# Rounding FP4 weights: three ScalarE passes and an addition on GpSimd or VectorE, against one ScalarE pass and two fused VectorE operations

## The chip, the cores and the metric

The kernel runs on 8 cores of one Trainium2 chip, as one program in which every core handles 4 of the 32 batch elements. The metric is the device time of the slowest core in microseconds (us). Five engines matter on each core: TensorE (PE in the profile, its weight loads PEld), VectorE (DVE), ScalarE (ACT), GpSimd (POOL) and SyncE (SP), which here issues the DMAs. Each works through its own instruction list in order; they meet through semaphores only.

## The reference, cut to what matters

One layer of cross attention (16 heads of width 16, keys and values both taken from the context) is followed by a feed-forward block whose activations and weights are rounded block by block to the FP4 grid. Only the rounding bears on the change:

```
def fp4_quant_dequant(x):                      # blocks of 16 along the last dim
    scale = max(max(abs(xb)) / 6.0, 1e-12)
    xn = xb / scale
    idx = searchsorted([0.25,0.75,1.25,1.75,2.5,3.5,5.0], abs(xn))
    return GRID[idx] * sign(xn) * scale        # GRID = 0,0.5,1,1.5,2,3,4,6
def fp4_linear(x, w):
    return einsum('bsk,nk->bsn', fp4_quant_dequant(x), fp4_quant_dequant(w))
x = x + relu(attention(layernorm(x), ctx) @ wo.T + wo_b)
n = layernorm(x)
x = x + fp4_linear(silu(fp4_linear(n, w_gate)) * fp4_linear(n, w_up), w_down)
```

Shapes: x 32x100x256, context 32x361x256, w_gate and w_up 704x256, w_down 256x704, all fp32.

## The kernel before, in words

**Attention.** For each of its 4 batch elements (b = 0 to 3) a core splits queries and keys into a high and a low fp16 part, spills both to HBM and loads them back stacked on the partitions. Batch 0 needs no stack for its row maxima; batches 1 to 3 do. For each head h, max_scores(b, h) (lines 1188 to 1214) puts a 100x361 score tile into one of three PSUM banks, ahead of it for b = 1 and 2 a matmul of ones into the same bank (L1204), and DVE's read_max(b, h) (L759) takes its negated row maximum. A bank is written again only when the maximum three heads earlier has been read. The maxima are turned on PE (turn_max), written as a further stacked row, and scores(b, n) (L1237) then makes 12 transposed score tiles that ACT exponentiates (L546), two PSUM banks in turn: scores n waits for exponential n - 2. attend, sum_rows, turn_reciprocals, normalize_att, project and middle finish the batch element.

**Weights.** The three weights are pieces 0, 1, 2 (w_gate, w_up, w_down) of 1536, 1536 and 1408 columns on 128 partitions. For each piece: DVE takes block maxima (L784), POOL scales (L391, L393), DVE inverts (L788), POOL multiplies (w_ratio, L385). Then comes the rounding. ACT's w_magic(i) makes three passes into w_g: Abs times 2^22 (L558), Relu minus LEAST (L561), Identity plus LEAST (L563); together they are max(|ratio| * 2^22, LEAST). w_round(i) adds that to w_raw: for pieces 0 and 1 on POOL (L404), for piece 2 on DVE (L794). w_grid(i) on DVE subtracts (L802), which leaves the rounded value in w_g. POOL multiplies it with the top and the rest of the scale (w_parts, L418, twice), PE transposes both parts in eight steps, turn_weights(i, 0) to (i, 7) (L1081, each with a matmul of ones into the bank ahead of it, L1045), and ACT copies each out of PSUM (w_copy, L568). The activations x and h have long been rounded in the fused way: DVE's round_of (L808) and grid_of (L814) hold the maximum inside.

**Order.** The order of every engine's list is written out by hand (SP from line 292, POOL from 438, ACT from 600, DVE from 876, PE from 1247). The stretches around the change:

- POOL: w_ratio(0), w_scales(1), w_ratio(1), w_round(0), w_split(0), low_keys(2), w_parts(0, 0) and (0, 1), w_round(1), w_split(1), low_keys(3), w_scales(2), w_parts(1, 0) and (1, 1), f_deviations(0), w_ratio(2).
- ACT: high_queries(1), w_magic(0), high_keys(2), high_queries(2), w_magic(1), then the exponentials of batch 0; w_magic(2) stands between exponentials (2, 7) and (2, 8), and high_x(0) comes after (2, 8).
- DVE: read_max(1, 1) to (1, 4), w_grid(0), read_max(1, 5) and on; read_max(2, 6) to (2, 8), w_grid(1), read_max(2, 9), reciprocal_sums(0), read_max(2, 10) to (2, 12), normalize_att(0); f_shifts(1), w_round(2), reciprocal_sums(2), and some steps later w_grid(2).
- PE: fill_turn_bank(30) (thirty matmuls of ones) ahead of max_scores(1, 0); then maxima of batch 1 mixed with scores of batch 0; turn_weights(0, 0), max_scores(1, 13) and (1, 14), a wait for the first w_copy, fill_turn_bank(20), attend(0, 0). Later max_scores(2, 12), turn_reciprocals(0), project(0) and, some steps on, turn_weights(1, 0); in batch 2 project(1), attend(2, 0), turn_weights(1, 4), scores(2, 10) and (2, 11), turn_max(3), which waits for low_x(0).

Of the kernel before, what the change touches and what calls it, by code (L numbers as in the profile page):

```python
# [16 lines left out]
ALU = mybir.AluOpType  # L17
ACT = mybir.ActivationFunctionType
# [7 lines left out]
P = 128  # L26
# [23 lines left out]
PIECES = 3  # L50
# [6 lines left out]
LEAST = 1.25 * ROUND  # L57
# [11 lines left out]
def xattn_ffn(nc, x, keys_t, values, mask, wo_t_in, w_gate, w_up, w_down, key_rows, query_rows, out):  # L69
    stack = ExitStack()  # L70
    with stack:
        def sb(name, shape, dt=F32):
            return stack.enter_context(nc.sbuf_tensor(name, shape, dt))

        def sem(name):
            return stack.enter_context(nc.semaphore(name))
# [6 lines left out]
        neg_half = sb("neg_half", [P, B])  # L83
        eps = sb("eps", [P, B])
        least = sb("least", [P, 1])
        minus_least = sb("minus_least", [P, 1])


        x_in = sb("x_in", [S, B, D])
# [28 lines left out]
        w_raw = [sb(f"w_raw{i}", [P, n]) for i, n in enumerate(w_n)]  # L118
        w_g = [sb(f"w_g{i}", [P, n]) for i, n in enumerate(w_n)]
# [19 lines left out]
        def wide_tiles(what, over):  # L139
# [30 lines left out]
            q_stats q_moments q_eps q_rstd q_shift q_normed q_turned q_high q_low k_high k_low  # L170
            max_ready max_read nm_turned nm_ready16 nm_ready scores_ready probs_ready attended att_copied
            sums_ready sums_recip rec_turned att_normed projected mid_ready f_stats f_moments f_eps f_rstd f_shift
            w_amaxed w_scaled w_raised w_inverted w_topped w_split w_ratioed w_abs w_above w_magic w_rounded w_rounded_last w_gridded w_parts w_turned w_copied
            x_valued x_amaxed x_scaled x_raised x_inverted x_ratioed x_magic x_rounded x_gridded x_dequantized x_turned x_high x_low
            h_valued h_amaxed h_scaled h_raised h_inverted h_ratioed h_magic h_rounded h_gridded h_dequantized h_turned h_high h_low
            gate_ready gate_up silu_ready part_summed y_ready stored""".split()
        s = {n: sem(n) for n in names}
# [46 lines left out]
        def _(sp):  # L224
# [57 lines left out]
                sp.dma_start(query_stack[SPLIT_ROWS:, b % STACKS].rearrange("o a c q -> o (a c) q"), neg_max_t16[b][:, :]).then_inc(max_row[b], 16)  # L282

            def stack_ones():
                sp.wait_ge(s["cleared"], 6)
                sp.dma_start(key_stack[SPLIT_ROWS:, :, :, :].rearrange("o i a l -> o (i a) l"), ones[0:STACKS * PAIRS, :]).then_inc(ones_row, 16)

            def store(b):
# [61 lines left out]
        def _(pool):  # L350
            def constants():
                nc.gpsimd.memset(ident[:, :], 0.0).then_inc(s["cleared"], 1)
                pool.wait_ge(s["cleared"], 1)
                nc.gpsimd.affine_select(out=ident[:, :], in_=ident[:, :], compare_op=ALU.not_equal, fill=1.0, base=0,
                                        pattern=[[-1, P]], channel_multiplier=1).then_inc(s["ident_ready"], 1)
                nc.gpsimd.memset(neg_half[:, :], -0.5).then_inc(s["cleared"], 1)
                nc.gpsimd.memset(eps[:, :], EPS).then_inc(s["cleared"], 1)
                nc.gpsimd.memset(least[:, :], LEAST).then_inc(s["cleared"], 1)
                nc.gpsimd.memset(minus_least[:, :], -LEAST).then_inc(s["cleared"], 1)
                nc.gpsimd.memset(ones[:, :], 1.0).then_inc(s["cleared"], 1)  # L360
                pool.wait_ge(s["cleared"], 6)

            def deviations(rstd, variance, cols, name, n):

# [18 lines left out]
            def w_ratio(i):  # L383
                pool.wait_ge(s["w_inverted"], i + 1)
                nc.gpsimd.tensor_tensor(by_block(w_raw[i][:, :]), by_block(w_raw[i][:, :]), per_block(w_inv[i][:, :], P, w_n[i]),  # L385
                                        ALU.mult).then_inc(s["w_ratioed"], 1)

            def scales_of(scale_ap, inv_ap, name, n):

                pool.wait_ge(s[f"{name}_amaxed"], n)  # L390
                nc.gpsimd.tensor_scalar(scale_ap, scale_ap, 1.0 / 6.0, 1e-12, ALU.mult, ALU.max).then_inc(s[f"{name}_scaled"], 1)  # L391
                pool.wait_ge(s[f"{name}_scaled"], n)
                nc.gpsimd.tensor_scalar(inv_ap, scale_ap, RAISED, None, ALU.mult).then_inc(s[f"{name}_raised"], 1)  # L393
# [3 lines left out]

            def take_scales(k, b):
                scales_of(scale[k][b % slots[k]][:, :], inv[k][b % slots[k]][:, :], k, b + 1)

            def w_round(i):

                pool.wait_ge(s["w_magic"], i + 1)
                nc.gpsimd.tensor_tensor(w_raw[i][:, :], w_raw[i][:, :], w_g[i][:, :], ALU.add).then_inc(s["w_rounded"], 1)  # L404

            def w_split(i):

                pool.wait_ge(s["w_topped"], i + 1)
                nc.gpsimd.tensor_tensor(w_low[i][:, :], w_scale[i][:, :], w_top[i][:, :], ALU.subtract).then_inc(s["w_split"], 1)

            def w_parts(i, k):

                pool.wait_ge(s["w_split"], i + 1)
                pool.wait_ge(s["w_gridded"], i + 1)
                if i:

                    pool.wait_ge(s["w_turned"], TURN0[i - 1] + (k + 1) * len(TURNS[i - 1]) // 2)
                nc.gpsimd.tensor_tensor(by_block(w_part[k][:, 0:w_n[i]]), by_block(w_g[i][:, :]), per_block((w_top, w_low)[k][i][:, :], P, w_n[i]),  # L418
                                        ALU.mult).then_inc(s["w_parts"], 1)
# [23 lines left out]
            w_ratio(0)  # L443
            w_scales(1)
            w_ratio(1)
            w_round(0)
            w_split(0)
            low_keys(2)
            w_parts(0, 0)
            w_parts(0, 1)  # L450
            w_round(1)
            w_split(1)
            low_keys(3)
            w_scales(2)
# [44 lines left out]
        def _(act):  # L499
# [8 lines left out]
            def high_keys(b):  # L508
                act.wait_ge(key_loaded[b], 16)
                slot_free(b, k_spilled, s["k_low"], 1)  # L510
                nc.scalar.copy(k_hi[b % 2][:, :, :], key_t[b][:, :, :]).then_inc(s["k_high"], 1)
# [14 lines left out]
            def high_queries(b):  # L526

                act.wait_ge(s["q_turned"], b + 1)
                act.wait_ge(s["sel_ready"], 3)
                slot_free(b, q_spilled, s["q_low"], 2)  # L530
                for c in range(2):
                    nc.scalar.activation(q_hi[b % 2][:, :, c, :], q_turn.rearrange("p (k q) -> p k q", k=HALVES), ACT.Copy,
                                         scale=head_mask[:, c:c + 1]).then_inc(s["q_high"], 1)
# [16 lines left out]
                act.wait_ge(s["attended"], KT * (b + 1))  # L550
                nc.scalar.copy(att_raw[b][:, :, :].rearrange("p g q -> p (g q)"), att_bank).then_inc(s["att_copied"], 1)

            def w_magic(i):
                act.wait_ge(s["w_ratioed"], i + 1)
                if i == 0:
                    act.wait_ge(s["mask_summed"], 1)

                nc.scalar.activation(w_g[i][:, :], w_raw[i][:, :], ACT.Abs, scale=ROUND).then_inc(s["w_abs"], 1)  # L558
                act.wait_ge(s["w_abs"], i + 1)
                act.wait_ge(s["cleared"], 6)  # L560
                nc.scalar.activation(w_g[i][:, :], w_g[i][:, :], ACT.Relu, bias=minus_least[:, :]).then_inc(s["w_above"], 1)  # L561
                act.wait_ge(s["w_above"], i + 1)
                nc.scalar.activation(w_g[i][:, :], w_g[i][:, :], ACT.Identity, bias=least[:, :]).then_inc(s["w_magic"], 1)  # L563

            def w_copy(i, n):
                srcs, rows, dst = TURNS[i][n]
# [38 lines left out]
            high_keys(1)  # L605
            normalize_queries(2)
            high_queries(1)
            w_magic(0)
            high_keys(2)
            high_queries(2)  # L610
            w_magic(1)
            for n in range(0, 2):
                exponentials(0, n)
            normalize_queries(3)
# [44 lines left out]
            w_copy(1, 3)  # L659
            for n in range(6, 8):  # L660
                exponentials(2, n)
            w_magic(2)
            exponentials(2, 8)
            high_x(0)
            exponentials(2, 9)
# [60 lines left out]
        def _(dve):  # L726
# [28 lines left out]
            def read_max(b, h):  # L755
                if h == 0 and b >= 2:
                    dve.wait_ge(s["nm_turned"], b - 1)
                dve.wait_ge(s["max_ready"], H * b + h + 1)
                nc.vector.tensor_reduce(neg_max[b % 2][:, h:h + 1], psum[0:S, MAXB + (H * b + h) % MAX_BANKS, 0:L], AX.X, ALU.max,  # L759
                                        negate=True).then_inc(s["max_read"], 1)  # L760
# [28 lines left out]
                nc.vector.tensor_scalar(w_top[i][:, :].bitcast(I32), w_scale[i][:, :].bitcast(I32), SCALE_TOP, None, ALU.bitwise_and).then_inc(s["w_topped"], 1)  # L789

            def w_round(i):

                dve.wait_ge(s["w_magic"], i + 1)
                nc.vector.tensor_tensor(w_raw[i][:, :], w_raw[i][:, :], w_g[i][:, :], ALU.add).then_inc(s["w_rounded_last"], 1)  # L794

            def w_grid(i):

                if i < PIECES - 1:
                    dve.wait_ge(s["w_rounded"], i + 1)
                else:  # L800
                    dve.wait_ge(s["w_rounded_last"], 1)
                nc.vector.tensor_tensor(w_g[i][:, :], w_g[i][:, :], w_raw[i][:, :], ALU.subtract).then_inc(s["w_gridded"], 1)  # L802

            def round_of(k, b):

# [94 lines left out]
            turned_max16(0)  # L900
            for h in range(1, 5):
                read_max(1, h)
            w_grid(0)
            for h in range(5, 16):
                read_max(1, h)
# [4 lines left out]
            low_queries(3)  # L910
            for h in range(6, 9):
                read_max(2, h)
            w_grid(1)
            read_max(2, 9)
            reciprocal_sums(0)
# [112 lines left out]
        def _(pe):  # L1028
# [18 lines left out]
            def turn_mask(after=None):  # L1047
                pe.wait_ge(s["ident_ready"], 1)
                pe.wait_ge(s["mask_summed"], 1)
                if after:  # L1050
                    wait_bank(after)
                nc.tensor.transpose(flag_turn, mask_sum[:, :], ident[0:S, 0:S]).then_inc(s["mask_turned"], 1)  # L1052
# [377 lines left out]
                down(3, 0, after=("down", 2))  # L1430
                down(3, 1)

            pe.wait_ge(s["cleared"], 6)
            turn_mask()
            turn_queries(0, after=("mask", 0))
            pe.wait_ge(s["mask_flagged"], 1)
# [50 lines left out]
```

## Time and profile before

| | us |
|---|---|
| time before, median of 3 (lowest, highest) | 138.52 (138.28, 141.38) |
| the profiled execution's own time | 139.19 |
| its span on its slowest core (core 5) | 137.1 |
| spans of the eight cores | 133.7 to 137.1 |
| PE, DVE, ACT, POOL busy on core 5 | 109.5, 95.2, 73.2, 70.7 |

The span runs from the first to the last instruction of a core; the 2.1 us between it and the execution's own time lie around it. Busy shares are means over stages that have different limits, so they say little by themselves: of the last two thirds of the span the profile's slices show PE busy nearly all the time, of the first third the DMA engines.

### The profile page before, as it was taken

Reading aid. Unit: us, or ns where it says so; the run is one execution under the profiler, and the core shown is the slowest. Engines: PE = TensorE matmul, PEld = TensorE weight load, DVE = VectorE, ACT = ScalarE, POOL = GpSimd, SP = SyncE. Lnnn points to the kernel's source line nnn. Section 1 sums busy time; section 2 is a strip of 40 time slices with the busy share of each in tenths; the row PEclk is TensorE's granted clock in tenths of the full one; section 3 lists DMA queues with packets and bytes.
Section 4 is the critical chain, followed back from the end, with each engine's and each line's share of the span. In section 5 each row is a group of like instructions: output and inputs, shape, how many; then the busy total and the mean of one; then the engine's idle time right before and its main releaser. Section 6 shows DMA issues by size and latency. Waiting matters only on the chain.

```text
span 137.1 us, 2979 instructions; the slowest of 8 cores (133.7 to 137.1 us)
## 1 busy us (share of the span) xinstructions
PE 109.5 (80%) x1127; PEld 81.5 (59%) x1127; DVE 95.2 (69%) x208; ACT 73.2 (53%) x145; POOL 70.7 (52%) x85
## 2 busy tenths in 40 slices
PE   0002548994199999999998999999999989799981
PEld 0001212452067568788775676878888878798881
DVE  2415899930079806696589898358789998999921
ACT  3026809649007706774457899785863356645310
POOL 3030994992004999009672212006958769999400
PEclk9999999999856999999999999999999999999999
DMA  2999689999934997459340000000000000001011
GB/s 57 265 296 322 221 99 234 211 149 216 178 91 67 259 174 271 130 124 191 56 123 5 0 0 5 1 5 0 7 0 0 5 0 5 0 0 33 28 33 35
DMA packets 11999, 13.35 MB, mean 97 GB/s; under 512 B 4104, under 2 KB 10448, under 8 KB 11984
## 3 DMA queue, kind: packets, MB, share of 16 engines
q1 hardware_dynamic: 11984, 13.14, 41.6%
q8 instruction: 10, 0.16, 0.5%
q14 instruction: 5, 0.04, 0.1%
HBM read 10.40 MB, written 2.71 MB: 96 GB/s over the span
## 4 chain that ended last, share of the span: by engine, by line
PE 44%; DMA 21%; DVE 13%; issue 6%; ACT 5%; POOL 5%; SPq 4%; ACTq 0%; POOLq 0%; DVEq 0%
PE psum L1141 9%; DMA key_t<-in_keys_t 7%; DMA query_rows<-q_lo 6%; PE psum L1237 6%; PE psum L1045 5%; PE psum L1204 5%; PE psum L1206 5%; PE psum L1133 5%; DMA key_stack<-key_rows 4%; DMA key_rows<-k_hi 3%; PE psum L1081 3%; PE psum L1110 3%; DVE w_raw L808 2%; PE psum L1089 2%; DVE w_g L814 2%
## 5 line engine op out<-in xcount | busy, mean ns | idle before, releaser
L759 DVE TENSOR_REDUCE neg_max<-psum 100x1 f32<-100x361 f32 x64 | 30.3, 522 | 14.0 <-PE psum L1206 13.8
L546 ACT ACTIVATE probs<-psum 128x400 f32<-128x400 f32 (+1 forms) x48 | 22.8, 507 | 15.2 <-PE psum L1237 15.0
L1045 PE MATMUL psum<-ones 128*128 128x361 f16 x74 | 17.6, 351 | 1.4 <-ACT wd_lo L568 0.8
L418 POOL TENSOR_TENSOR w_part_hi<-w_g,w_top 128x1536 fp32r<-128x1536 f32 (+1 forms) x3 | 8.2, 2738 | 18.1 <-DVE w_g L802 18.1
L1206 PE MATMUL psum<-key_stack,query_stack 96*100 96x361 f16 x48 | 16.7, 355 | 0.4 <-DVE neg_max L759 0.3
L1204 PE MATMUL psum<-ones 128*100 128x361 f16 x32 | 11.9, 373 | 4.9 <-DMA key_stack<-key_rows 4.9
L1237 PE MATMUL psum<-query_stack,key_stack 97*128 97x200 f16 (+1 forms) x96 | 15.0, 258 | 0.4 <-ACT probs L546 0.2
L1045 PEld LDWEIGHTS psum<-ones 128*128 128x128 f16 x74 | 7.8, 108 | 8.1 <-issue 4.6
L1237 PEld LDWEIGHTS psum<-query_stack,key_stack 97*128 97x128 f16 (+1 forms) x96 | 9.0, 113 | 4.3 <-ACT probs L546 1.3
L1141 PE MATMUL psum<-wgu_hi,x_hi 128*100 128x352 f32 x32 | 10.8, 338 | 0.0
L1211 PE MATMUL psum<-k_hi,q_hi 32*100 32x361 f16 x16 | 7.3, 531 | 4.3 <-DVE neg_max L759 2.5
L1133 PE MATMUL psum<-probs,val_ones 128*17 128x100 f32 (+1 forms) x384 | 10.6, 251 | 0.0
L1141 PE MATMUL psum<-wgu_lo,x_hi 128*100 128x352 f32 x32 | 10.3, 323 | 0.0
L1141 PE MATMUL psum<-wgu_hi,x_lo 128*100 128x352 f32 x32 | 10.3, 323 | 0.0
L1052 PE MATMUL psum<-ident,mask_sum 100*1 100x100 f32 x1 | 0.3, 322 | 11.2 <-ACT w_g L597 11.2
L385 POOL TENSOR_TENSOR w_raw<-w_raw,w_inv 128x1536 f32<-128x1536 f32 (+1 forms) x3 | 8.2, 2732 | 1.7 <-DVE w_inv L788 1.7
L426 POOL TENSOR_TENSOR x_ratio<-x_val,x_inv 100x256 f32<-100x256 f32 x4 | 2.5, 622 | 12.5 <-DVE x_inv L834 12.5
L1204 PEld LDWEIGHTS psum<-ones 128*100 128x100 f16 x32 | 4.5, 142 | 6.9 <-DMA key_stack<-key_rows 5.3
L1133 PEld LDWEIGHTS psum<-probs,val_ones 128*17 128x17 f32 (+1 forms) x384 | 7.8, 97 | 1.5 <-issue 0.6
L418 POOL TENSOR_TENSOR w_part_lo<-w_g,w_scale 128x1536 fp32r<-128x1536 f32 (+1 forms) x3 | 8.2, 2736 | 0.0
L1206 PEld LDWEIGHTS psum<-key_stack,query_stack 96*100 96x100 f16 x48 | 6.6, 138 | 2.2 <-DVE neg_max L759 1.0
L435 POOL TENSOR_TENSOR w_g<-w_g,h_scale 100x352 f32<-100x352 f32 x8 | 6.5, 811 | 2.7 <-DVE w_g L814 2.7
(110 smaller groups left out, 278.5 us busy)
## 6 DMA issues: line engine op xcount, KB each, us to landing
key_stack<-key_rows SPq DMA_DIRECT2D x12, 180.5 KB, 5.7
val_ones<-in_values SPq DMA_DIRECT2D x4, 408.0 KB, 4.1
key_t<-in_keys_t SPq DMA_DIRECT2D x4, 361.0 KB, 10.0
query_stack<-query_rows SPq DMA_DIRECT2D x12, 100.0 KB, 4.7
w_raw<-in_w_gate SPq DMA_DIRECT2D x1, 768.0 KB, 9.9
w_raw<-in_w_up SPq DMA_DIRECT2D x1, 768.0 KB, 11.9
key_rows<-k_hi SPq DMA_DIRECT2D x4, 180.5 KB, 5.6
key_rows<-k_lo SPq DMA_DIRECT2D x4, 180.5 KB, 7.1
```

The source lines that it names most:

```text
L385: nc.gpsimd.tensor_tensor(by_block(w_raw[i][:, :]), by_block(w_raw[i][:, :]), per_block(w_inv[i][:, :], P, w_n[i]), ALU.mult).then_inc(s[" ...
L418: nc.gpsimd.tensor_tensor(by_block(w_part[k][:, 0:w_n[i]]), by_block(w_g[i][:, :]), per_block((w_top, w_low)[k][i][:, :], P, w_n[i]), ALU. ...
L435: nc.gpsimd.tensor_tensor(by_block(deq[k][i][:, :]), by_block(grid[k][i][:, :]), per_block(scale[k][i][:, :], S, widths[k]), ALU.mult).the ...
L546: nc.scalar.activation(probs[kt][0:rows, j, :, :].rearrange("p g q -> p (g q)"), psum[0:rows, SCORE + n % 2, 0:GS * S], ACT.Exp).then_inc( ...
L759: nc.vector.tensor_reduce(neg_max[b % 2][:, h:h + 1], psum[0:S, MAXB + (H * b + h) % MAX_BANKS, 0:L], AX.X, ALU.max, negate=True).then_inc ...
L1045: nc.tensor.matmul(psum[:, TURN, 0:cols], ones[:, 0:P], ones[:, 0:cols], start=True, stop=True)
L1133: last = nc.tensor.matmul(att_bank[PAIR * j:PAIR * j + VW, g * S:(g + 1) * S], val_ones[b][0:rows, kt, h * VW:(h + 1) * VW], probs[kt][0:r ...
L1141: product = nc.tensor.matmul(dst, lhs(l, k), rhs(r, k), start=(first and i == 0), stop=(last and i == len(terms) - 1))
L1204: nc.tensor.matmul(dst, ones[:, 0:S], ones[:, 0:L], start=True, stop=True)
L1206: last = nc.tensor.matmul(dst, query_stack[0:SPLIT_ROWS, b % STACKS, a, c, :], key_stack[0:SPLIT_ROWS, b % STACKS, a, :], start=True, stop ...
L1211: last = nc.tensor.matmul(dst, q_hi[0][rows, half, c, :], k_hi[0][rows, half, :], start=True, stop=not masked)
L1237: last = nc.tensor.matmul(dst, key_stack[0:used, b % STACKS, a, n0:n0 + rows], query_stack[0:used, b % STACKS, a, :, :].rearrange("p c q - ...
```

## The change

The two ACT passes that made the maximum go, for all three pieces, and with them the constant minus_least and two semaphores. POOL's addition for pieces 0 and 1 goes. DVE makes the addition for all three pieces, and both of its operations take the maximum with LEAST inside (scalar_tensor_tensor, as for x and h). In DVE's list w_round(0) is put directly ahead of w_grid(0), w_round(1) directly ahead of w_grid(1); w_round(2) and w_grid(2) stay where they were. In ACT's list w_abs(i) stands where w_magic(i) stood. The count of cleared constants that SP, POOL and PE wait for is 5 where it was 6.

```diff
-            def w_round(i):                      # POOL
-                pool.wait_ge(s["w_magic"], i + 1)
-                nc.gpsimd.tensor_tensor(w_raw[i][:, :], w_raw[i][:, :], w_g[i][:, :], ALU.add).then_inc(s["w_rounded"], 1)
...
             w_ratio(1)
-            w_round(0)
             w_split(0)
             low_keys(2)
             w_parts(0, 0)
             w_parts(0, 1)
-            w_round(1)
             w_split(1)
...
-            def w_magic(i):                      # ACT
+            def w_abs(i):
                 act.wait_ge(s["w_ratioed"], i + 1)
                 if i == 0:
                     act.wait_ge(s["mask_summed"], 1)
                 nc.scalar.activation(w_g[i][:, :], w_raw[i][:, :], ACT.Abs, scale=ROUND).then_inc(s["w_abs"], 1)
-                act.wait_ge(s["w_abs"], i + 1)
-                act.wait_ge(s["cleared"], 6)
-                nc.scalar.activation(w_g[i][:, :], w_g[i][:, :], ACT.Relu, bias=minus_least[:, :]).then_inc(s["w_above"], 1)
-                act.wait_ge(s["w_above"], i + 1)
-                nc.scalar.activation(w_g[i][:, :], w_g[i][:, :], ACT.Identity, bias=least[:, :]).then_inc(s["w_magic"], 1)
...
             def w_round(i):                      # DVE
-                dve.wait_ge(s["w_magic"], i + 1)
-                nc.vector.tensor_tensor(w_raw[i][:, :], w_raw[i][:, :], w_g[i][:, :], ALU.add).then_inc(s["w_rounded_last"], 1)
+                dve.wait_ge(s["w_abs"], i + 1)
+                nc.vector.scalar_tensor_tensor(w_raw[i][:, :], w_g[i][:, :], LEAST, w_raw[i][:, :], ALU.max, ALU.add).then_inc(s["w_rounded"], 1)
             def w_grid(i):
-                if i < PIECES - 1:
-                    dve.wait_ge(s["w_rounded"], i + 1)
-                else:
-                    dve.wait_ge(s["w_rounded_last"], 1)
-                nc.vector.tensor_tensor(w_g[i][:, :], w_g[i][:, :], w_raw[i][:, :], ALU.subtract).then_inc(s["w_gridded"], 1)
+                dve.wait_ge(s["w_rounded"], i + 1)
+                nc.vector.scalar_tensor_tensor(w_g[i][:, :], w_g[i][:, :], LEAST, w_raw[i][:, :], ALU.max, ALU.subtract).then_inc(s["w_gridded"], 1)
...
             for h in range(1, 5):
                 read_max(1, h)
+            w_round(0)
             w_grid(0)
...
             for h in range(6, 9):
                 read_max(2, h)
+            w_round(1)
             w_grid(1)
```

## Rows read from the trace of the kernel before

**Rows 1.** Spans and mean granted TensorE clock of cores.

```profile
core 2: 136.5 us, clock 0.975
core 5: 137.1 us, clock 0.975
```

**Rows 2.** Chain that ended last, core 5: start us, us, what.

```profile
31.17 6.08 DMA key_stack<-key_rows
...
46.62 0.60 ACT wgu_hi L568
...
47.26 3.24 PE psum L1045 x20
...
80.37 1.48 ACT w_g L561
```

**Rows 3.** Groups of instructions by shape, and one line's own (ns min/median/max).

```profile
L404 POOL TENSOR_TENSOR w_raw<-w_raw,w_g 128x1536 f32<-128x1536 f32 x2 | 6.9, 3435 | 0.0
L561 ACT ACTIVATE w_g<-w_g,minus_least 128x1536 f32<-128x1536 f32 x2 | 3.2, 1577 | 0.1
L802 DVE TENSOR_TENSOR w_g<-w_g,w_raw 128x1536 f32<-128x1536 f32 x2 | 3.5, 1748 | 0.0
L794 DVE TENSOR_TENSOR w_raw<-w_raw,w_g 128x1408 f32<-128x1408 f32 x1 | 1.6, 1604 | 0.0
...
L808 DVE SCALAR_TENSOR_TENSOR w_raw<-w_g,w_raw x8: 519/615/945, 106.1 to 127.5; 100x352 f32<-100x352 f32 x8
```

**Rows 4.** Timeline of DVE, core 5, around w_grid(0).

```profile
39.13 2.16 DVE L759 TENSOR_REDUCE neg_max<-psum 100x1 f32<-100x361 f32 x4
41.21 1.75 DVE L802 TENSOR_TENSOR w_g<-w_g,w_raw 128x1536 f32<-128x1536 f32 x1
42.87 3.61 DVE L759 TENSOR_REDUCE neg_max<-psum 100x1 f32<-100x361 f32 x8
```

**Rows 5.** Timeline of POOL, core 5.

```profile
26.24 3.43 POOL L404 TENSOR_TENSOR w_raw<-w_raw,w_g 128x1536 f32<-128x1536 f32 x1
...
43.10 2.81 POOL L418 TENSOR_TENSOR w_part_hi<-w_g,w_top 128x1536 fp32r<-128x1536 f32 x1 [11.56 <-DVE w_g L802]
...
61.59 2.81 POOL L418 TENSOR_TENSOR w_part_hi<-w_g,w_top 128x1536 fp32r<-128x1536 f32 x1 [6.55 <-DVE w_g L802]
```

**Rows 6.** Timeline of ACT, core 5, around w_magic(0) and w_magic(1).

```profile
25.92 0.80 ACT L511 CAST k_hi<-key_t 128x722 f16<-128x722 f32 x1 [0.53 <-PE psum L1211]
...
41.69 0.90 ACT L546 ACTIVATE probs<-psum 128x400 f32<-128x400 f32 x2 [7.16 <-PE psum L1237]
```

**Rows 7.** Timeline of DVE, core 5, around w_grid(1).

```profile
59.70 1.75 DVE L802 TENSOR_TENSOR w_g<-w_g,w_raw 128x1536 f32<-128x1536 f32 x1
...
62.92 0.26 DVE L768 RECIPROCAL att_rec<-psum 100x16 f32<-100x16 f32 x1 [1.03 <-PE psum L1089]
```

**Rows 8.** Timeline of PE, core 5: max_scores(2, 12) and turn_weights(1, 0).

```profile
63.42 0.32 PE L1204 MATMUL psum<-ones 128*100 128x361 f16 x1
...
69.23 0.58 PE L1081 MATMUL psum<-ident_r,w_part_hi 128*128 128x128 f32 x4
```

**Rows 9.** Timeline of core 5 behind w_magic(2): low_x(0) and scores(2, 11).

```profile
84.23 0.36 DVE L838 TENSOR_TENSOR x_lo<-psum,x_hi 128x200 fp32r<-128x200 f32 x1
...
84.41 0.17 PEld L1237 LDWEIGHTS psum<-query_stack,key_stack 97*105 97x105 f16 x2 [0.25 <-ACT probs L546]
```

**Rows 10.** Timeline of core 5: w_ratio(2) on POOL and f_shifts(0) on DVE.

```profile
70.28 2.59 POOL L385 TENSOR_TENSOR w_raw<-w_raw,w_inv 128x1408 f32<-128x1408 f32 x1
...
70.35 2.54 DVE L739 SCALAR_TENSOR_TENSOR f_shift<-f_moment,f_rstd 100x1 f32<-100x1 f32 x1 [0.31 <-POOL f_rstd L368]
```

**Rows 11.** Core 2: timeline of PE, of DVE, and one stretch (length, PE busy, PEclk, DMA).

```profile
40.14 0.82 PE L1237 MATMUL psum<-query_stack,key_stack 97*128 97x200 f16 x4 [0.88 <-DMA query_stack<-neg_max_t]
...
41.61 1.14 DVE L759 TENSOR_REDUCE neg_max<-psum 100x1 f32<-100x361 f32 x2 [0.27 <-PE psum L1206]
...
41.00:44.40 3.40, 3.40 (x15) 0.50 0.89 205
```

More of the change, by code:

```diff
@@ L85, in xattn_ffn @@
         least = sb("least", [P, 1])
-        minus_least = sb("minus_least", [P, 1])
         x_in = sb("x_in", [S, B, D])
@@ L172, in xattn_ffn @@
             sums_ready sums_recip rec_turned att_normed projected mid_ready f_stats f_moments f_eps f_rstd f_shift
-            w_amaxed w_scaled w_raised w_inverted w_topped w_split w_ratioed w_abs w_above w_magic w_rounded w_rounded_last w_gridded w_parts w_turned w_copied
+            w_amaxed w_scaled w_raised w_inverted w_topped w_split w_ratioed w_abs w_rounded w_gridded w_parts w_turned w_copied
             x_valued x_amaxed x_scaled x_raised x_inverted x_ratioed x_magic x_rounded x_gridded x_dequantized x_turned x_high x_low
@@ L284, in stack_ones @@
             def stack_ones():
-                sp.wait_ge(s["cleared"], 6)
+                sp.wait_ge(s["cleared"], 5)
                 sp.dma_start(key_stack[SPLIT_ROWS:, :, :, :].rearrange("o i a l -> o (i a) l"), ones[0:STACKS * PAIRS, :]).then_inc(ones_row, 16)
@@ L358, in constants @@
                 nc.gpsimd.memset(least[:, :], LEAST).then_inc(s["cleared"], 1)
-                nc.gpsimd.memset(minus_least[:, :], -LEAST).then_inc(s["cleared"], 1)
                 nc.gpsimd.memset(ones[:, :], 1.0).then_inc(s["cleared"], 1)
-                pool.wait_ge(s["cleared"], 6)
+                pool.wait_ge(s["cleared"], 5)
             def deviations(rstd, variance, cols, name, n):
@@ L607, in _ @@
             high_queries(1)
-            w_magic(0)
+            w_abs(0)
             high_keys(2)
             high_queries(2)
-            w_magic(1)
+            w_abs(1)
             for n in range(0, 2):
@@ L661, in _ @@
                 exponentials(2, n)
-            w_magic(2)
+            w_abs(2)
             exponentials(2, 8)
@@ L1431, in attend_and_feed @@
                 down(3, 1)
-            pe.wait_ge(s["cleared"], 6)
+            pe.wait_ge(s["cleared"], 5)
             turn_mask()
```

## The prediction

> **What bounds the kernel now.** I read the cores first. The metric is the slowest core, and that is core 5 in the profiled execution, with core 2 close behind [rows 1]; a core that finishes early may lose time without anyone noticing.
>
> Then the chain of waits of core 5. Up to 37.25 us it runs over DMAs: the last link is the load of the stacked keys of batch 1, issued at 31.17 and landed 6.08 later [rows 2]. Behind that the chain is a run of PE instructions nearly back to back. Two links ahead matter here. The first weight copy (46.62, 0.60) releases the twenty matmuls of ones at 47.26 [rows 2], and what feeds that copy is w_grid(0) on DVE, then the first w_parts on POOL. And in batch 2 the chain goes over ACT's second pass of w_magic(2), at 80.37 [rows 2]. So the chain has one link that the change lengthens and one that it removes, and the timelines of the single engines have to say what each is worth.
>
> The timelines answer like this. Around w_grid(0) DVE has no idle time: four maxima end at 41.29, w_grid follows at once, then eight maxima stand shoulder to shoulder, 3.61 us or 0.45 each [rows 4]. PE can't run ahead of them, since it has three banks only. POOL's w_parts waits 11.56 us for w_grid(0), begins 0.14 after it and takes 2.81 [rows 5]. So at 41 to 47 us DVE sets the pace twice over, through the maxima and through the first weight part. ACT and POOL idle there: ACT waits 7.16 us ahead of 41.69 [rows 6].
>
> **The change part by part.** The durations are those of core 5's profiled execution.
>
> *What one added VectorE operation costs.* The trace has the two-operand subtraction of 1536 columns at 1748 ns and the addition of 1408 at 1604 [rows 3]: 144 ns for 128 columns, 1.125 per column. The fused form with a maximum inside appears at 352 columns, at best in 519 ns and by its median in 615 [rows 3]. A line through the two-operand rows gives 1748 - 1184 x 1.125 = 416 at 352 columns, one at 1.04 per column (519 less a fixed 152) gives 1.75 us for 1536. Both ends: 1.75 us if the fused form costs at 1536 what the plain one does, 2.7 if the median (615 / 352 = 1.75 ns per column) held at that length. I take 1.75, since the best case is what an operation costs that nothing holds up, and the plain form is the nearest row. Then w_grid(i) changes its form at no cost, and so do both DVE operations of piece 2.
>
> *Piece 0, +1.8.* w_round(0) starts where w_grid(0) did, at 41.21, and ends at 42.96. w_grid(0) needs its result and can't overlap with it, as independent neighbours on DVE do by some 0.08 [rows 4]; it ends at about 44.75. Read_max(1, 5) and its seven followers, back to back already, come 1.8 later, and POOL's part ends at 44.75 + 0.14 + 2.81 = 47.70 where it ended at 45.91 [rows 4, 5]: 1.8 by either way. turn_weights(0, 0), the copy and the twenty matmuls all move by that, and PE works without a pause behind them. Bounds: 0.5 where PE is slower than DVE there (a rival below), 1.8 plus 1.9 for two operations at the upper price.
>
> *What is saved for piece 0 and 1 on ACT and POOL, 0.* The two ACT passes are 1.58 us each [rows 3]. With w_magic(0) over 3.2 us sooner, ACT's next item, high_keys(2), still starts at 25.92, because it waits for PE's last maximum of batch 0 [rows 6]. With w_magic(1) shorter, ACT waits longer for the exponentials at 41.69, which depend on the DMA of the keys [rows 2, 6]. POOL's addition at 26.24, 3.43 us [rows 5], also lies in front of that DMA, and POOL then idles 11.56 us; low_keys(2) comes up to 3.4 us earlier, but SP spills it only behind stack_max(0), which needs the maxima of batch 0 turned after 38 us. If that cover were gone the savings would be worth at most their own length, 3.2 and 3.4; nothing in the rows removes it. POOL's second addition goes from a stretch in which POOL waits 6.55 us for w_grid(1) anyway [rows 5].
>
> The Trainium skill (Perfetto Trace Analysis, section Optimizing Scalar/DVE Operations) says that moving operations between GpSimd and VectorE might not help, since the two share an SBUF port. By that the addition taken back from POOL would cost DVE nothing net, and the sum would be 1.8 lower in piece 0. The trace disagrees: POOL's 3.43 us at 26.24 [rows 5] fell in a stretch in which DVE made block maxima and then waited for ACT, so they held DVE up nowhere, while w_round(0) falls in one without a gap [rows 4].
>
> *Piece 1, +0.3.* DVE has some slack here: in its own time w_round(1) runs 59.70 to 61.45, w_grid(1) to about 63.2, read_max(2, 9) to about 63.7. PE's max_scores(2, 12) stood at 63.42 [rows 8] and needs that maximum: 0.3 late. reciprocal_sums(0), at 62.92 before [rows 7], comes at 63.6 to 63.9 and falls under the same delay. POOL's part now ends at 61.59 + 1.8 + 2.81 = 66.2, well ahead of turn_weights(1, 0) at 69.23 [rows 5, 8]; its second ends at 69.0, just ahead of f_deviations(0). Bounds: 0 and the whole 1.8; I take 0.3, as the row of max_scores(2, 12) says.
>
> *Piece 2, -0.1.* Two ACT passes go, 2.9 us by their rows at 1408 columns (80.37 to 83.25), and the chain runs over them [rows 2]. But that chain names only who came last. PE meanwhile had project(1), attend(2, 0) and weights to do, and when it reached scores(2, 11) it waited 0.25 us for ACT, no more [rows 9]. Behind it turn_max(3) waits for low_x(0), which DVE ends at 84.59 [rows 9] whatever ACT does, since DVE has two maxima ahead of it: of the 0.25 some 0.1 is left. w_round(2) on DVE stands behind f_shifts(1) and is not what waits for ACT. Bounds: 0 and -2.9; I take -0.1 by the wait that PE shows.
>
> **Sum.** 1.8 + 0.3 - 0.1 = +2.0. The profiled execution's 139.19 (span 137.1 and 2.1 around it) becomes 141.2. The median of the runs shown is 0.67 below the profiled one, so 138.52 becomes 140.5: 1.4% more, which is inside the 2% that a measurement of this kernel can about tell from no change.
>
> **Rivals.**
>
> *The clock stays low longer, 142.2.* Behind the long DMA wait TensorE drops to 1.2 GHz. On core 5 it is back at 2.4 GHz at 43.4, just before the new pause of PE (some 1.5 us from 43.6). A core that is still low then could stay low. Core 2 stands for it: its PE paused 0.88 us for a DMA at 40.14 and the clock was at 1.2 GHz over all of 41.0 to 44.4 [rows 11], though PE was busy in it throughout. Another 3.4 us like that costs half of it, 1.7, on top of 140.5. Against it: on core 5 the clock rises before the pause comes.
>
> *The moved addition is hidden where PE is slow, 139.2.* On core 2, at 1.2 GHz, DVE waited for PE between maxima behind w_grid(0) (0.27 before the pair at 41.61 [rows 11], 1.5 us over all the pauses up to 47). There piece 0 would cost about 0.5 and the sum is 0.7. It decides if the slowest core is one like core 2; core 5, the slowest, shows DVE without a gap [rows 4].
>
> *ACT's way really was the bound: not slower, 137.7.* If the chain's word holds and the 2.9 us of w_magic(2) are on the path, the sum is 1.8 + 0.3 - 2.9 = -0.8. It decides if PE's 0.25 us of waiting at scores(2, 11) hides an earlier slowing by ACT of what PE did before. For it speaks the chain [rows 2]; against it that wait's size [rows 9].
>
> *DVE is held by POOL, 143.0.* A DVE operation with two operands in SBUF can be stopped by a running POOL operation: f_shifts(0), one column wide, took 2.54 us and ended with POOL's 2.59 us multiplication [rows 10]. If w_round or w_grid met POOL so, another 2.5 us would come on top. On the times above POOL is idle at 41.2 to 44.8 and at 61.5 to 65, since it waits for w_grid itself [rows 5]; so it would need POOL late by many us. The Trainium skill (SBUF — State Buffer, section SBUF: two separate sides) has the same as an exclusive lock for the whole instruction, which the 2.54 us agree with.
>
> *The addition is free,* as the first rule would have it: 138.7. I give it little, for the reason above.
>
> **How the numbers follow.** Forecast 0.61 (139.9 to 141.2 on its own), clock 0.15, hidden 0.12, ACT 0.05, held by POOL 0.05, free 0.02. The range from 139.1 to 142.2 takes in the forecast, the hidden case and most of the clock case. Slower by over 2% means above 141.3: most of the clock case, the POOL case and the forecast's upper end with a fused operation dearer than 1.75, together 0.23. Faster by over 2% (below 135.8) is reached by no case as priced: 0.02. The rest, 0.75, lies within 2%.
>
> **What would show it.** Right: on DVE two fused operations of 1.75 us back to back ahead of read_max(1, 5); the first w_parts 1.8 later behind the landing of the stacked keys than before; twenty matmuls of ones later by as much; max_scores(2, 12) later by 0.3 more; ACT's exponential (2, 8) nearly 3 us earlier relative to project(1), with PE unmoved. Wrong: a fused operation well over 1.75 us; PE moving by far more or less than 1.8 at the twenty matmuls; a PE stretch at 1.2 GHz behind 44 us on the slowest core; or PE gaining over 1 us between project(1) and turn_max(3).

## The result, and the profile after

The changed kernel takes 142.24 us (median of 6 runs, 141.06 to 142.85) beside 138.78 for the kernel before: a ratio of 1.031 with a 95% interval of 1.020 to 1.042. Measured again in a later call (e5 below), it was 1.022 (1.016 to 1.028). Some executions run some per cent longer, with cores at a lower clock; the ratios leave such runs out while the medians keep them, the traces of e6 and e9 to e12 come from such runs, and e1 to e4 have no ratio, since only one run of the kernel before (136.30) in their call was free of it. The forecast was 140.5, with a range up to 142.2; by the medians the loss is 3.5 us (2.8 in the later call) where 2.0 were expected.

The profiled execution took 141.87, its slowest core 139.6. The view of the cores (span and mean granted TensorE clock), where it answers to [rows 1]:

```profile
core 2: 139.2 us, clock 0.963
core 3: 139.6 us, clock 0.963
...
core 5: 137.4 us, clock 0.975
...
core 7: 137.5 us, clock 0.963
```

In the profiled execution of the kernel before no core was below 0.975; three of the eight are now at 0.963. That is the first sign of what the sum of the forecast left out.

DVE's timeline on core 3, the slowest, answers to [rows 4]:

```profile
37.90 1.91 DVE L745 TENSOR_REDUCE neg_max<-psum 100x1 f32<-100x361 f32 x4
39.73 1.75 DVE L779 SCALAR_TENSOR_TENSOR w_raw<-w_g,w_raw 128x1536 f32<-128x1536 f32 x1
41.51 1.76 DVE L783 SCALAR_TENSOR_TENSOR w_g<-w_g,w_raw 128x1536 f32<-128x1536 f32 x1
43.18 2.60 DVE L745 TENSOR_REDUCE neg_max<-psum 100x1 f32<-100x361 f32 x5
46.18 1.14 DVE L745 TENSOR_REDUCE neg_max<-psum 100x1 f32<-100x361 f32 x2 [0.40 <-PE psum L1189]
```

The two fused operations cost 1.75 and 1.76, as priced, and stand back to back. But behind them it is DVE that waits now: 0.40 us for PE ahead of the last row, where [rows 4] had eight maxima without a gap. PE's timeline on the same core shows why (the last row is the twenty matmuls of ones):

```profile
36.73 0.36 PE L1187 MATMUL psum<-ones 128*100 128x361 f16 x1 [3.20 <-DMA key_stack<-key_rows]
...
43.76 0.54 PE L1187 MATMUL psum<-ones 128*100 128x361 f16 x1 [0.93 <-DVE neg_max L745]
...
49.46 3.24 PE L1028 MATMUL psum<-ones 128*128 128x361 f16 x20
```

The matmul at 43.76 takes 0.54 us, not 0.36: PE runs at 1.2 GHz. From the landing of the stacked keys to the twenty matmuls it is 12.73 us, where core 5 of the kernel before took 9.96 (37.30 to 47.26). From that core's span to this one's it is 2.5 us more: 2.77 in this stretch and 0.30 behind it, less 0.57 because the keys landed sooner. By stretches (start and end, length, PE busy, granted clock, DMA) on core 3 and on core 5 of the changed kernel:

```profile
42.00:45.40 3.40, 2.47 (x12) 0.50 0.75 157
45.40:48.70 3.30, 3.30 (x17) 0.50 0.96 178
48.70:52.00 3.30, 3.30 (x22) 0.98 1.01 224
```

```profile
38.00:40.00 2.00, 1.02 (x8) 1.00 0.56 68
40.00:42.00 2.00, 0.96 (x4) 0.62 1.16 291
42.00:44.00 2.00, 2.00 (x10) 0.50 0.66 134
44.00:46.00 2.00, 2.00 (x13) 0.50 0.98 188
```

Core 3 is at 1.2 GHz (0.50) up to 48.7, where core 5 of the kernel before was back at 2.4 GHz at 43.4. Core 5 shows the worse half: it came to the pause at 2.4 GHz, PE idled 2.00 us for DVE from 39.04 on, and the clock fell in that pause. (PE had waited 0.60 us for a DMA, the row of maxima, up to 37.37, and the clock stood at 1.00 for 3 us after that.) The Trainium skill (TensorE: Matmul & The Clock Gate, section Why this matters for your kernels) advises against idle gaps of TensorE between bursts of matmuls, but the gaps that it names are longer; by this trace 2.00 us were enough. Not every such pause does it. PE on core 0 of the changed kernel waited 2.17 us for DVE, its granted clock stayed at 1.00 behind it, and the matmuls went on at full speed:

```profile
35.60 0.54 PE L1187 MATMUL psum<-ones 128*100 128x361 f16 x1 [3.79 <-DMA key_stack<-key_rows]
...
43.43 0.36 PE L1187 MATMUL psum<-ones 128*100 128x361 f16 x1 [2.17 <-DVE neg_max L745]
...
47.23 3.24 PE L1028 MATMUL psum<-ones 128*128 128x361 f16 x20
```

Two more readings settle the smaller terms. PE's rows of the changed kernel on core 3 that answer to [rows 8], then project(1) and project(2) in both kernels (after on core 3, before on core 5):

```profile
65.95 0.36 PE L1187 MATMUL psum<-ones 128*100 128x361 f16 x1 [0.16 <-DVE neg_max L745]
...
82.95 1.94 PE L1093 MATMUL psum<-wo_t,att_raw 128*100 128x256 f32 x8
...
94.75 1.89 PE L1093 MATMUL psum<-wo_t,att_raw 128*100 128x256 f32 x8
```

```profile
80.38 1.94 PE L1110 MATMUL psum<-wo_t,att_raw 128*100 128x256 f32 x8
...
92.20 1.89 PE L1110 MATMUL psum<-wo_t,att_raw 128*100 128x256 f32 x8
```

From the twenty matmuls to max_scores(2, 12) it is now 16.49 us (65.95 - 49.46) and was 16.16 (63.42 - 47.26): piece 1 costs 0.33. From project(1) to project(2), the stretch with w_magic(2) in it, it is 11.80 and was 11.82: piece 2 gives back nothing, though ACT now exponentiates 3.0 us sooner relative to project(1).

ACT's row for exponential (2, 8), which stood at 83.25, 2.87 us behind project(1), now stands ahead of it:

```profile
82.80 0.51 ACT L537 ACTIVATE probs<-psum 105x400 f32<-105x400 f32 x1
```

### The profile page after: what moved, and what is told of

Read it like the earlier page. It is cut to its first block, busy times and chain, and to the rows that moved or that the text cites. A ratio compares the mean times of both kernels' runs of the same rounds, so it can differ in the third digit from the quotient of the medians.

```text
span 139.6 us, 2969 instructions; the slowest of 8 cores (135.5 to 139.6 us)
## 1 busy us (share of the span) xinstructions
PE 112.0 (80%) x1127; PEld 82.5 (59%) x1127; DVE 99.0 (71%) x210; ACT 64.1 (46%) x139; POOL 63.9 (46%) x82
## 4 chain that ended last, share of the span: by engine, by line
PE 40%; DVE 22%; DMA 20%; issue 5%; POOL 5%; SPq 3%; ACT 2%; POOLq 0%; DVEq 0%; ACTq 0%
PE psum L1124 9%; DMA key_t<-in_keys_t 7%; DVE neg_max L745 5%; DMA key_rows<-k_lo 5%; DMA key_stack<-key_rows 5%; PE psum L1028 5%; PE psum L1220 4%; PE psum L1116 4%; PE psum L1189 4%; PE psum L1093 4%; PE psum L1187 4%; DMA key_rows<-k_hi 3%; PE psum L1064 3%; DVE w_g L783 3%; DVE w_raw L779 2%
## 5 line engine op out<-in xcount | busy, mean ns | idle before, releaser
L1028 PE MATMUL psum<-ones 128*128 128x361 f16 x74 | 18.7, 370 | 1.4 <-ACT wd_lo L554 0.8
L1220 PE MATMUL psum<-query_stack,key_stack 97*128 97x200 f16 (+1 forms) x96 | 15.5, 268 | 0.6 <-DMA query_stack<-neg_max_t 0.3
```

Of the source, the lines that this page charges most:

```text
L1028: nc.tensor.matmul(psum[:, TURN, 0:cols], ones[:, 0:P], ones[:, 0:cols], start=True, stop=True)
L1220: last = nc.tensor.matmul(dst, key_stack[0:used, b % STACKS, a, n0:n0 + rows], query_stack[0:used, b % STACKS, a, :, :].rearrange("p c q - ...
```

## The experiments

All comparisons between kernels use two lengths read from each core of a profile. The *gap* is from the first matmul of ones behind the landing of batch 1's stacked keys to the start of the twenty matmuls (12.73 on core 3 above). The *rest* is from there to the end of the core's span; its smallest value over the cores belongs to cores that wait for no DMA in it. In the table: gap over the eight cores (smallest, mean, largest), smallest rest, and the median time with the kernel before beside it.

| kernel | gap, us | smallest rest | time, before beside it |
|---|---|---|---|
| before | 8.97, 9.53, 10.78 | 89.64 | 138.78 |
| changed | 11.63, 12.52, 12.97 | 90.01 | 142.24, 138.78 |
| e1_dummy | 10.50, 11.65, 12.71 | 89.66 | 140.62, 139.20 |
| e2_only0 | 10.76, 12.08, 12.98 | 89.62 | 141.44, 139.20 |
| e3_only12 | 8.97, 9.27, 10.51 | 89.99 | 138.20, 139.20 |
| e4_early0 | 8.26, 9.06, 10.37 | 89.99 | 139.17, 139.20 |
| e5_after_again | 10.77, 12.38, 13.77 | 90.02 | 143.42, 140.59 |
| e6_fill10 | 10.76, 11.58, 12.38 | 90.02 | 142.07, 140.59 |
| e7_early0_spill | 11.91, 14.22, 15.80 | 90.00 | 144.77, 140.59 |
| e8_early01_spill | 11.62, 13.30, 15.25 | 89.64 | 144.49, 140.59 |
| e9_half0 | 8.97, 9.72, 10.75 | 90.10 | 140.61, 140.12 |
| e10_before_early0 | 8.80, 9.09, 9.67 | 89.86 | 140.63, 140.12 |
| e11_early01 | 8.26, 9.21, 10.50 | 89.80 | 140.75, 140.12 |
| e12_early01_fill40 | 8.60, 10.03, 12.06 | 89.71 | 140.51, 140.12 |

For e1 to e4 there is no ratio; they are compared by medians and by these lengths.

Split at the start of DVE's first weight operation behind the landing, the gap shows where the loss lies. The part ahead of that operation is as long in both kernels (3.28 us before and 3.24 after, in the mean over the cores). The part behind it grows from 6.26 to 9.29, by 3.03. Its smallest value grows from 6.04 to 7.84 (core 0 above), which is 1.80 of that; the other 1.2 us are on cores whose clock is at 1.2 GHz behind PE's pause. In the changed kernel these are seven: on cores 1, 2, 4, 5 and 6 the clock fell in the pause or within 2 us behind it, on cores 3 and 7 it had fallen earlier and stayed down for some 10 us. In the traces of the kernel before, of e6 and of e9, the clock falls at most once on a core up to the twenty matmuls, within some 2 us of the landing of the keys, and never in or behind a pause for DVE.

**Is it the length of VectorE's work, or what left ACT and POOL? (e1, e2, e3)** The first adds a useless operation and changes nothing else:

```diff
             for h in range(1, 5):
                 read_max(1, h)
+            nc.vector.tensor_tensor(w_g[2][:, :], w_raw[2][:, :], w_raw[2][:, :], ALU.add).then_inc(s["w_extra"], 1)
             w_grid(0)
```

> The kernel before with one VectorE addition of 1408 columns (1.6 us, result unused) put ahead of w_grid(0); ACT's passes and POOL's additions stay. Theory (the time is lost by VectorE's longer pause between the maxima, 1.8 us of it directly and about 1 us through TensorE's clock, which drops or rises late because PE pauses too): 1.6 + 1.0, so about 141.3, ratio 1.018. Rival A (length alone, the clock would be the same): +1.6, about 140.4, ratio 1.012. Rival B (the loss comes from what was taken off ACT and POOL, which shifts other work): no more than +1, ratio below 1.007.

The second and third give the new rounding to some pieces alone. Each step asks for its piece and has semaphores of its own, and the old passes stay for the other pieces; of the edit only this is shown:

```diff
             def w_round(i):                      # POOL; e3 has (1, 2) in place of (0,) here and below
+                if i in (0,):
+                    return
...
             def w_magic(i):                      # ACT, behind the Abs pass
+                if i in (0,):
+                    return
...
             def w_round(i):                      # DVE
+                if i in (0,):
+                    dve.wait_ge(s[f"wa_{i}"], 1)
+                    nc.vector.scalar_tensor_tensor(w_raw[i][:, :], w_g[i][:, :], LEAST, w_raw[i][:, :], ALU.max, ALU.add).then_inc(s[f"wr_{i}"], 1)
```

> Only piece 0 is rounded in the new way; pieces 1 and 2 as before. Theory: nearly the whole loss, +2.8, about 141.6, ratio 1.020. Rival A: +1.8, ratio 1.013. Rival C (the loss lies in pieces 1 and 2): +1 at most, ratio below 1.007.

> Pieces 1 and 2 are rounded in the new way, piece 0 as before. Theory: +0.3 for piece 1 and 0 for piece 2, about 139.1, ratio 1.002. Rival C: most of the loss, +2 or more, ratio over 1.015. If ACT's two passes for piece 2 had been on the path: -2.5, ratio 0.982.

e1_dummy took 140.62, 1.4 over the kernel before (138.79 to 142.04). That is nearer to rival A (+1.6) than to the theory (+2.6), but a median over such a spread doesn't tell them apart; the gaps do. On its two cores at a mean clock of 1.000 they are 10.50 and 10.51, which is 1.53 over the 8.97 of the kernel before. On five others (0, 2, 4, 5, 6) the clock fell at the pause, and the part behind DVE's operation is 8.7 to 9.8 where those two have 7.58. So one operation more costs its own length where the clock stays up, and 1 to 2 us on top where it falls. e2_only0 holds nearly all of the loss (141.44, +2.2; gaps 10.76 at 2.4 GHz and up to 12.98), which leaves rival C out. e3_only12 loses nothing (138.20), its gaps are those of the kernel before, and its smallest rest is 0.35 longer, which is piece 1; with e2's rest of 89.62 that places piece 1's cost. Core 4 of e2_only0, at 2.4 GHz throughout, shows the direct part by itself: PE waits 2.16 us for a maximum and the twenty matmuls stand 10.76 behind the landing.

```profile
33.50 0.36 PE L1212 MATMUL psum<-ones 128*100 128x361 f16 x1 [1.68 <-DMA key_stack<-key_rows]
...
40.45 0.36 PE L1212 MATMUL psum<-ones 128*100 128x361 f16 x1 [2.16 <-DVE neg_max L763]
...
44.26 3.24 PE L1053 MATMUL psum<-ones 128*128 128x361 f16 x20
```

**Is the rest TensorE's clock? (e5, e6)** The changed kernel unaltered, and with ten matmuls of ones in PE's pause:

```diff
                 for n in range(2, 4):
                     scores(0, n)
+                fill_turn_bank(10)
                 for h in range(8, 10):
                     max_scores(1, h)
```

> The changed kernel unaltered, beside the ones below. All theories: about +3 on the kernel before (ratio 1.02 to 1.04).

> The changed kernel with ten matmuls of ones into the idle transpose bank (1.6 us at 2.4 GHz, 3.0 at 1.2) ahead of max_scores(1, 8), where PE pauses for VectorE's two operations. They add work and take away only the pause. Theory (1 us of the loss is the clock that falls or stays low because PE pauses): on cores that come to the pause at 2.4 GHz the clock stays there and the twenty matmuls start 10.8 behind the landing of the stacked keys where the changed kernel has 12 to 13; about 1 us less than the changed kernel, 141. Rival A (the clock falls for another reason): 12.5 as before, time the same or up to 1.5 more where the ten run at 1.2 GHz.

Ratios to the kernel before: e5 1.022 (1.016 to 1.028), e6 1.013 (1.007 to 1.020). Ten matmuls of work added, and the kernel is faster by 0.9%, some 1.3 us by the medians. The intervals overlap, but each of the four runs behind e6's ratio (141.34 to 142.54) is below each of the five behind e5's (142.87 to 143.83), and the lengths agree. Three of e6's cores have a mean clock of 1.000 and gaps of 10.76 to 10.77, the direct cost and nothing else. The five on which the clock had already fallen around the landing have 11.8 to 12.4; there the ten run at 1.2 GHz too. Core 4's PE, with the ten in place and 0.58 us of pause left, and its clock over the pause:

```profile
39.99 1.70 PE L1028 MATMUL psum<-ones 128*128 128x361 f16 x10
42.27 0.36 PE L1187 MATMUL psum<-ones 128*100 128x361 f16 x1 [0.58 <-DVE neg_max L745]
...
46.07 3.24 PE L1028 MATMUL psum<-ones 128*128 128x361 f16 x20
```

```profile
40.50:44.00 3.50, 2.92 (x19) 1.00 0.94 195
```

**Is it the place? (e9, and e4)** One of the two operations, or both, into the stretch in which DVE waits for the stacked keys:

```diff
             read_max(0, 15)
+            w_round(0)          # e9; e4 also moves w_grid(0) here
             read_max(1, 0)
...
-            w_round(0)
             w_grid(0)
```

> The changed kernel with w_round(0) alone moved into VectorE's idle stretch (ahead of read_max(1, 0)); w_grid(0) stays between read_max(1, 4) and (1, 5), where the kernel before had its one operation. Theory: the loss at piece 0 goes, direct part and clock alike, though ACT and POOL do the new, smaller work: the twenty matmuls 9.0 behind the landing on cores at 2.4 GHz and 9.5 to 10.8 on others, as before; time ratio 1.00 to 1.005 (piece 1 keeps its 0.3). Rival B (the new form costs something by what it takes off ACT and POOL): ratio over 1.015.

> The changed kernel with w_round(0) and w_grid(0) moved ahead of read_max(1, 0), into the stretch in which VectorE waits for the stacked keys. Theory: both operations leave the path and PE's pause with them: 1.75 less than before at w_grid(0), 0.3 more for piece 1, and a clock no worse than before: about 137, ratio 0.987, the x20 matmuls of ones about 7.3 to 8 us behind the landing of the stacked keys where the changed kernel had 12.5. Rival (the fused operations or the savings on ACT and POOL cost something anywhere they stand): 140 or more.

e9_half0 is the clearest run of the study: ratio 1.001 (0.997 to 1.006), gaps back to 8.97 at the least and 9.72 in the mean, with all of ACT's and POOL's savings in it. Rival B falls. On its core 2 the first operation fills idle time, and 4.27 us of that are left:

```profile
29.48 1.75 DVE L779 SCALAR_TENSOR_TENSOR w_raw<-w_g,w_raw 128x1536 f32<-128x1536 f32 x1
35.50 0.53 DVE L745 TENSOR_REDUCE neg_max<-psum 100x1 f32<-100x361 f32 x1 [4.27 <-PE psum L1189]
```

e4_early0 missed its expectation: 139.17, level with the kernel before, where 137 was expected, and gaps of 8.3 to 8.8 on cores at 2.4 GHz where 7.3 to 8 was. What was won went to waits for two DMAs. PE on core 0:

```profile
37.81 0.50 PE L1220 MATMUL psum<-query_stack,key_stack 97*128 97x200 f16 x4 [0.76 <-DMA query_stack<-neg_max_t]
...
42.96 3.24 PE L1028 MATMUL psum<-ones 128*128 128x361 f16 x20
...
49.69 0.36 PE L1187 MATMUL psum<-ones 128*100 128x361 f16 x1 [1.39 <-DMA key_stack<-key_rows]
```

scores(0, 0) waits 0.76 for the row of maxima; without it the gap would be 7.85. Four cores of the kernel before wait there too (0.41 to 1.17), in e4 it is seven. max_scores(2, 0) waits 1.39 for batch 2's stack; in the kernel before two cores wait for it (0.90 and 0.40), in e4 five (0.68 to 1.44). Core 0's rest is 91.64, 2 us over the smallest of the kernel before.

**Can the second wait be taken away? (e7, e8)** SyncE's two spills of batch 2's low parts moved ahead of stack_max(0):

```diff
+            spill_queries(2, 1)
+            spill_keys(2, 1)
             stack_max(0)
-            spill_queries(2, 1)
             stack_queries(2, 0)
-            spill_keys(2, 1)
             load_values(0)
```

> The changed kernel with piece 0's two operations in VectorE's idle stretch (as e4_early0), and with SyncE's two spills of batch 2's low parts ahead of stack_max(0). Theory (in e4_early0 the time won at piece 0 was lost again to the load of batch 2's stack, for which PE waited 1.4 us on core 0): the wait at max_scores(2, 0) goes, 1 to 1.5 less than e4_early0, about 137.8. Rival (the wait is not on the slowest core, or the spills moved up slow the load of batch 1): 139 or more.

> e7_early0_spill with piece 1's two operations moved too, into the stretch in which VectorE waits while PE runs the twenty matmuls of ones (ahead of read_max(1, 15)). Theory: another 0.3 less (the delay of max_scores(2, 12)), about 137.5; not to be told from e7_early0_spill by this measurement. Rival: read_max(1, 15) comes late and PE waits for it, +0.5 or more.

Both missed, and by much: ratios of 1.027 (1.020 to 1.035) and 1.029 (1.021 to 1.038). The wait at max_scores(2, 0) is gone, but scores(0, 0) now waits 5.33 us on core 1, and the twenty matmuls come 15.7 behind the landing:

```profile
46.06 0.82 PE L1220 MATMUL psum<-query_stack,key_stack 97*128 97x200 f16 x4 [5.33 <-DMA query_stack<-neg_max_t]
...
52.83 3.24 PE L1028 MATMUL psum<-ones 128*128 128x361 f16 x20
```

stack_max(0), a transfer of 3.1 KB, was issued at 39.05 behind the two spills and was there only at 45.9. e8's smallest rest, 89.64, is that of the kernel before, so piece 1's cost does vanish when its two operations move to DVE's idle time:

```diff
-            for h in range(5, 16):
+            for h in range(5, 15):
                 read_max(1, h)
+            w_round(1)
+            w_grid(1)
+            read_max(1, 15)
             read_max(2, 0)
```

**Is there a version that beats both? (e10, e11, e12)** The kernel before with its w_grid(0) ahead of read_max(1, 0); e4_early0 with the piece 1 edit just shown (SyncE's list unaltered); and that with fill_turn_bank(40) in place of 30 ahead of max_scores(1, 0).

> The kernel before, its single w_grid(0) moved ahead of read_max(1, 0). Theory: as e4_early0, since a place in VectorE's idle stretch costs nothing for one operation or two: gaps of 8.3 to 8.8 on cores at 2.4 GHz, and part of the gain lost to the load of batch 2's stack; ratio 0.985 to 1.0. Rival (the second operation cost e4_early0 its gain): under 0.985.

> The changed kernel with both operations of pieces 0 and 1 moved into VectorE's idle stretches, SyncE's list as in the changed kernel. Theory: e4_early0 less the 0.3 of piece 1; the stretch behind the twenty matmuls 0.3 shorter on cores that wait for no DMA (89.7 where the changed kernel has 90.1); ratio about 0.99 to 1.0.

> e11_early01 with forty matmuls of ones instead of thirty ahead of max_scores(1, 0), 1.6 us more at 2.4 GHz. Theory (TensorE's clock falls in the wait for the stacked keys, since PE idles there 1 to 5 us): the wait is shorter, fewer cores fall to 1.2 GHz and the slowest core is faster: ratio about 0.985. Rival: the clock falls as often, or the forty end behind the landing: no gain or +0.5 on e11_early01.

e10_before_early0: 1.004 (0.999 to 1.008), a little above what was expected. Its gap is 0.4 shorter in the mean and its time no better; six cores wait 0.40 to 1.78 us for batch 2's stack, so by these waits it loses its gain where e4 does, with one operation as with two. (Core 0, with 1.78, has a rest of 93.34, and its clock falls once more behind that wait.) e11_early01: 1.015 (1.008 to 1.023), but the ratio rests on two of its seven runs, and the medians, 140.75 and 140.12, are only 0.4% apart; this one is inconclusive. e12_early01_fill40: 0.997 (0.991 to 1.002), no gain over the kernel before that can be told, and its gaps still go up to 12.06: on core 0 PE waited only 2.19 us behind the forty, and the clock fell all the same. So no version is shown to beat the kernel before; e9 and e12 undo the loss.

## Why the prediction was wrong

*What bounds the kernel.* Right for cores at 2.4 GHz, as the 1.53 of e1 shows: the stretch from 41 to 47 us was bound by DVE's maxima and by the first weight part.

*The added operation, 1.75 us.* Right, 1.75 and 1.76. Of the two lines that led there only the first was evidence: 1.04 per column and a fixed 152 is, within rounding, the line from the 519 at 352 columns to the plain 1748 at 1536, so it gives 1.75 there by its making.

*Piece 0, +1.8.* Right as the direct part: 8.97 becomes 10.76 at 2.4 GHz throughout (core 4 of e2, three cores of e6). But it was mis-sized as the whole: the mean gap grew by 2.99 (9.53 to 12.52), so another 1.2 us stood where the sum of the forecast had none. This is the step that failed: it priced what DVE's second operation delays, and put at nothing what PE's new pause does to PE's clock. The sign named for it came, a stretch at 1.2 GHz behind 44 us on the slowest core (to 48.7 on core 3).

*ACT and POOL, 0.* Right; e9 has all the savings and none of the gain or loss.

*Piece 1, +0.3.* Right, 0.33 in the trace, 0.35 to 0.4 by the rests of e2 and e3. *Piece 2, -0.1.* It was 0.0 (11.82 and 11.80): the chain's 2.9 us over ACT lay beside other work of PE. With 3.0 + 0.3 the sum would have been 3.3, beside 3.5 measured.

*Where the choice went wrong.* The clock was there as a rival, at 142.2, and 142.24 came; that the two agree so closely is in part luck, since its 1.7 us were reckoned for a slow core that stays slow. It got 0.15, because core 5 of the one profiled execution was back at 2.4 GHz at 43.4, just ahead of the pause. That read one core's timing as if all cores and runs shared it, though core 2 stood beside it [rows 11] and the landing of the keys varied by 3 us over the cores. And the rival was too narrow: it had a slow core stay slow, as cores 3 and 7 did, and not a fast one fall, as five others did. What e6 shows is that filling the pause leaves cores that come to it at 2.4 GHz at 10.76, and that no clock falls there any more. That all of the 1.2 us is the clock follows from the gaps at a mean clock of 1.000 (10.50 in e1, 10.76 in e2 and e6) beside those on slower cores, and was not shown by a run that held every core at 2.4 GHz.

*The addition is free.* It was not: taking it back cost DVE its full length, 1.75 us. What the Trainium skill (Perfetto Trace Analysis, section Optimizing Scalar/DVE Operations) says of such moves between GpSimd and VectorE, that they might not help, did not hold here, as the prediction argued.

*The other rivals.* The hidden case falls with the gaps, none of which is below 11.63 in the changed kernel; ACT's way falls with the 11.80 between project(1) and project(2); being held by POOL falls with the 1.75 and 1.76 of the two operations.

## What to carry to other kernels

An operation on the engine that sets the pace can cost more than its length if it makes TensorE pause and TensorE's clock falls: price that pause on every core and not only on the one that was slowest. Before removing passes from idle engines, look at which engine takes the work and at what point of its list; 1.75 us were free some 10 us earlier in DVE's list (e9) and cost some 3 where they stood. And a chain of waits names the last to come, not what its removal is worth: the 2.9 us on ACT were worth nothing.

## What was not expected of the hardware

A transfer of 3.1 KB took 6.9 us from issue to landing (39.05 to 45.9 on core 1 of e7) behind two spills, where the four transfers of this kind on core 5 of the kernel before took 1.7 us each. The length of a pause alone did not say whether the clock would fall: 2.00 us sent it down on core 5 of the changed kernel, while 2.17 us on its core 0 and 2.16 us on core 4 of e2 did not. And in e12 forty matmuls of ones in place of thirty, which left PE a wait of 2.19 us on core 0, did not keep the clock up there.
